# Last layer with 64 experts: each of two lots of tokens gets blocks of its own, and the first lot's blocks stand beside the routing of the second

**Profiler page.** How to read it: one execution, slowest core, us unless ns; L and a number is a source line. 1 busy time by engine, 2 the same in 40 slices (tenths; PEclk the granted TensorE clock), 3 DMA queues, 4 the chain that set the end, 5 groups by cost and what they waited for, 6 DMA issues and landing times.

```text
span 1492.1 us, 26934 instructions
## 1 busy us (share of the span) xinstructions
PE 1081.3 (72%) x10359; PEld 889.5 (60%) x10359; DVE 887.0 (59%) x2382; ACT 526.8 (35%) x1125; POOL 465.1 (31%) x599
## 2 busy tenths in 40 slices
PE   3825723898978978396676378499798898898663
PEld 2714512767668766395565277478577677676452
DVE  5685678774757666232785211176696795787622
ACT  2233523273523635031221155224424325234321
POOL 2021021052722454202315500286062161253114
PEclk9556555898969989598775599799899999999776
DMA  9100000000000000374100388300000000003053
GB/s 305 37 15 1 20 16 7 3 16 1 2 1 15 18 1 2 112 233 153 29 8 26 101 256 261 117 22 22 9 1 2 9 1 9 1 2 123 13 149 85
DMA packets 66286, 82.15 MB, mean 55 GB/s; under 512 B 17704, under 2 KB 53232, under 8 KB 65904
## 3 DMA queue, kind: packets, MB, share of 16 engines
q1 hardware_dynamic: 62064, 72.02, 15.5%
q0 software_dynamic: 4096, 8.40, 1.9%
HBM read 65.06 MB, written 15.34 MB: 54 GB/s over the span
## 4 chain that ended last, share of the span: by engine, by line
PE 49%; DVE 27%; POOL 8%; DMA 7%; issue 5%; ACT 3%; SPq 0%; DVEq 0%; POOLq 0%; ACTq 0%
PE psum L576 40%; PE psum L580 9%; DMA region_a<-e_dram 5%; DVE stats L1566 2%; DVE soft L1984 2%; DVE mx L1987 1%; POOL sorted_dram L2633 1%; POOL region_a L2709 1%; DVE region_b L1566 1%; DVE mv L1570 1%; POOL soft L2568 1%; DVE region_a L1576 1%; POOL region_a L2568 1%; DVE xn L1576 1%; DVE region_b L1885 1%
## 5 line engine op out<-in xcount | busy, mean ns | idle before, releaser
L576 PE MATMUL psum<-xnT,wd 128*128 128x256 f32 x600 | 156.2, 416 | 1.6 <-DVE t_a L2179 1.6
L576 PEld LDWEIGHTS psum<-xnT,wd 128*128 128x128 f32 x600 | 121.3, 209 | 21.0 <-DVE t_a L2179 2.0
L2500 POOL TENSOR_TENSOR veps<-mv,eps 128x2 f32<-128x2 f32 (+1 forms) x52 | 11.5, 221 | 371.7 <-DVE mv L1570 371.3
L580 PE MATMUL psum<-consts,xn 128*128 128x128 f32 x88 | 25.9, 399 | 133.2 <-DVE xn L1576 126.7
L576 PE MATMUL psum<-region_b,region_a 128*128 128x128 f32 (+1 forms) x696 | 94.2, 295 | 18.8 <-DMA region_a<-e_dram 17.7
L580 PE MATMUL psum<-consts,soft 128*128 128x128 f32 x416 | 68.8, 294 | 51.9 <-DVE soft L1791 18.7
L2610 POOL TENSOR_TENSOR region_b<-t_a,t_b 128x256 f32<-128x256 f32 x128 | 92.4, 727 | 43.7 <-DVE t_b L2179 36.6
L576 PEld LDWEIGHTS psum<-region_b,region_a 128*128 128x128 f32 (+1 forms) x696 | 85.0, 205 | 28.1 <-DMA region_a<-e_dram 24.3
L580 PEld LDWEIGHTS psum<-consts,xn 128*128 128x128 f32 x88 | 14.8, 169 | 143.6 <-issue 135.0
L1217 ACT ACTIVATE probsT<-psum 128x512 f32<-128x512 f32 (+1 forms) x130 | 69.2, 557 | 80.0 <-PE psum L580 74.7
L1213 ACT ACTIVATE soft<-soft 128x512 f32<-128x512 f32 (+1 forms) x110 | 66.7, 607 | 83.8 <-POOL soft L2568 59.8
(11 more groups left out here) (463 smaller groups left out, 2776.0 us busy)
## 6 DMA issues: line engine op xcount, KB each, us to landing
region_a<-e_dram SPq DMA_DIRECT2D x39, 514.0 KB, 4.8
region_a<-e_dram SPq DMA_DIRECT2D x19, 768.0 KB, 5.7
wd<-wd_dram SPq DMA_DIRECT2D x1, 4582.0 KB, 24.4
region_b<-e_dram SPq DMA_DIRECT2D x1, 4096.0 KB, 13.3
y_sorted_dram<-region_b SPq DMA_DIRECT2D x58, 64.0 KB, 4.7
region_b<-sorted_dram SPq DMA_DIRECT2D x13, 256.0 KB, 3.1
sorted_dram<-hpad SPq DMA_DIRECT2D x1, 3072.0 KB, 13.3
region_c<-sorted_dram SPq DMA_DIRECT2D x12, 256.0 KB, 3.5
```

The source lines that it names most:

```text
L576: return nc.tensor.matmul(o, l, r, start=start, stop=stop)
L580: return nc.tensor.transpose(o, i, ident[0:n, 0:n])
```

**Old kernel.**

| | us |
|---|---|
| median of 3 runs (1484.8 to 1491.77) | 1488.33 |
| the profiled execution's own time | 1493.93 |
| its span in the profile | 1492.1 |
| busy: PE, DVE, ACT, POOL | 1081.3, 887.0, 526.8, 465.1 |
| mean granted PE clock | 0.818 |

**Reference program.**

```python
    def _L3_ffn_ref(x, gate_w, gate_b, expert_w, expert_b):
        ...
        xt = x.reshape(-1, d)
        logits = xt @ gate_w.T + gate_b
        gates = jax.nn.softmax(logits, axis=-1)
        sel = jnp.argmax(gates, axis=-1)
        order = jnp.argsort(sel)
        xs = xt[order]
        counts = jnp.bincount(sel, length=E).astype(jnp.int32)
        ys = jax.lax.ragged_dot(xs, expert_w, counts)
        ys = ys + expert_b[sel[order]]
        out = jnp.zeros((xt.shape[0], expert_w.shape[-1]), dtype=ys.dtype)
        out = out.at[order].set(ys)
        return out.reshape(b, s, -1)
    ...
    x = x + _L3_ffn_ref(_layernorm(x, axis=-1), L3_ffn_gate_w, L3_ffn_gate_b, L3_ffn_expert_w, L3_ffn_expert_b)
```

**Modification.** The two lots no longer share blocks: the first lot has eleven quads and the second nine (QUADS is 20 instead of 12), and the expert table is made for each lot. The first lot's quads take turns with `choose` and `route_last` of the last group, on steps set by CHOOSE_STEPS and the pauses; ACT evicts both halves of these quads, while the second lot's halves go to ACT and DVE as before. The first lot's rows are loaded as soon as its twelve tiles are scattered. The gathers come in two parts, twelve tiles when the first lot's results are written and four at the end. `route_last` loses the operations that joined the second lot to the first one's blocks. Besides, in the first layer's attention (`l1f`, two rounds of four streams) two of the four masked copies of the queries are made by ACT instead of POOL. ACT's `quads` is the counterpart of PE's and is left out here.

```diff
@@ -48,7 +48,9 @@
 
 BLOCK = 64
 QUAD = TOK // BLOCK
-QUADS = -(-(NSEQ * SEQ // BLOCK + E3 - 1) // QUAD)
+LAST_TOK = TPG * P
+FIRST_QUADS = -(-((NSEQ * SEQ - LAST_TOK) // BLOCK + E3 - 1) // QUAD)
+QUADS = FIRST_QUADS + -(-(LAST_TOK // BLOCK + E3 - 1) // QUAD)
 SLOTS = QUADS * TOK
 QPP = 4
 PASSES = QUADS // QPP
...
+SHARED_EVICTIONS = False
+PART_QUADS = range(0, FIRST_QUADS), range(FIRST_QUADS, QUADS)
+NORM_STEPS, CHOOSE_STEPS = ((3, 5), (0, 1)), ((7, 8, 10), (3, 5, 8))
...
+        def y_reader(part, i):
+
+            return "dve" if i and (part or SHARED_EVICTIONS) else "act"
...
-                yield from pause(7)
+                first, second, third = CHOOSE_STEPS[q == GROUPS - 1]
+                yield from pause(first)
...
+            def table(part):
+                b = R_.claim(pe, 0, (("e3", STREAMS), "block", part), "dve")
+                pe.wait_ge(sig("e_block", 1).sem, part + 1)
+                R_.fill(0, (("e3", STREAMS), "block", part), tr(b[0:1, 0:P], block_expert))
+                yield
+
+            def choose_and_table(q):
+                yield from choose(q)
+                if q >= GROUPS - 2:
+                    yield from pause(3 if q == GROUPS - 2 else 5)
+                    yield from table(q - GROUPS + 2)
...
+            def quads(part):
+                own = PART_QUADS[part]
...
+                def blocks(n, i, columns_of):
+                    g, q = divmod(n, QPP)
+                    b = E_.claim(pe, g, ("y", q, i), y_reader(part, i))
+                    for k in range(4 * i, 4 * i + 4):
+                        ins = mm(b[0:BLOCK, P * (k % 4):P * (k % 4) + P], sortedT[:, q, BLOCK * k:BLOCK * k + BLOCK],
+                                 w3_e[:, bass.ds(columns_of[k], D)])
+                    E_.fill(g, ("y", q, i), ins)
+
+                R_.wait_read(pe, 0, (("e3", STREAMS), "block", part))
...
+                for n in own:
+                    if n + 1 < own.stop:
+                        sorted_turn(n + 1)
...
+                    E_.wait_read(pe, n // QPP, ("T", n % QPP))
+                    blocks(n, 0, columns_of)
+                    yield
+                    blocks(n, 1, columns_of)
+                    yield
...
+            wait_load(pe, "exp3")
+            take_turns(quads(0), choose_and_table(GROUPS - 1))
+            take_turns(quads(1))
...
@@ -1393,8 +1418,10 @@
                 READY = stage("d1", "ready", s)
                 act.wait_ge(READY.sem, READY.at(g, 0))
                 for r in range(4):
-                    own.did(nc.scalar.activation(W.mT[:, r, :], W.t_a[:, 1, :], ACT.Identity, scale=C["headmask"][:, r:r + 1]),
-                            READY if r == 3 else None)
+                    own.did(nc.scalar.activation(W.mT[:, r, :], W.t_a[:, 1, :], ACT.Identity, scale=C["headmask"][:, r:r + 1]))
+                for i in range(2, 4):
+                    own.did(nc.scalar.activation(W.grouped4[i], W.t_a[:, 0, :], ACT.Identity, scale=C["rowgroup_q"][:, i:i + 1]),
+                            READY if i == 3 else None)
                 yield
                 yield from softmax_heads(own, g, t, s, W)
                 evac(D_, own, g, (t, "oT"), W.oT, N2)
...
-                own.did(V.scalar_tensor_tensor(sums3[0][:, E3:], rooms, -1.0 / BLOCK, nb, ALU.mult, ALU.add))
+                own.did(V.tensor_copy(sums3[0][:, E3:], nb))
...
-                if part == 0:
-                    own.did(V.tensor_tensor(mine, mine, per_expert(moved), ALU.add))
-                else:
-                    own.did(V.tensor_tensor(g4[:, :, :], mine, per_expert(rooms), ALU.is_ge))
-                    own.did(V.tensor_tensor(moved, moved, shifts, ALU.subtract))
-                    own.sync()
-                    own.did(V.tensor_tensor(g4[:, :, :], g4[:, :, :], per_expert(moved), ALU.mult))
-                    own.did(V.tensor_tensor(mine, mine, per_expert(shifts), ALU.add))
-                    own.sync()
-                    own.did(V.tensor_tensor(mine, mine, g4[:, :, :], ALU.add))
+                own.sync()
+                own.did(V.tensor_reduce(block_expert, below, AX, ALU.add))
+                own.did(V.tensor_scalar(moved, moved, float(BLOCK), float(TOK * PART_QUADS[part].start), ALU.mult, ALU.add))
+                own.sync()
+                own.did(V.tensor_scalar(block_expert, block_expert, float(E3 - 1), float(D), ALU.min, ALU.mult), sig("e_block", 1))
+                yield
+                own.did(V.tensor_tensor(mine, mine, per_expert(moved), ALU.add))
...
+            def quads(own, part):
+                for n in PART_QUADS[part]:
+                    g, q = divmod(n, QPP)
+                    yield
+                    if y_reader(part, 1) == "dve":
+                        if g > 0:
+                            wait_load(dve, ("y_out", q), g - 1)
+                        b = E_.take(dve, g, ("y", q, 1))
+                        E_.done(own, g, ("y", q, 1), V.tensor_copy(y_blocks[:, q, 512:1024], b[0:BLOCK, :]))
+                    yield
...
-                if q == GROUPS - 2:
-                    yield from route_last(own, 0)
+                if q >= GROUPS - 2:
+                    yield from route_last(own, q - GROUPS + 2)
+                    yield from pause(0 if q == GROUPS - 2 else 2)
+                    yield from table(own, q - GROUPS + 2)
...
+            take_turns(quads(own, 0), choose_last(own, GROUPS - 1))
+            take_turns(quads(own, 1))
...
-                    own.did(G.tensor_scalar(W.grouped4[0], q, rows[:, 0:1], None, ALU.mult), RG)
-                    for i in range(1, 4):
-                        own.did(G.tensor_scalar(W.grouped4[i], q, rows[:, i:i + 1], None, ALU.mult), RG if i == 3 else None)
+                    for i in range(2):
+                        own.did(G.tensor_scalar(W.grouped4[i], q, rows[:, i:i + 1], None, ALU.mult), RG)
...
-            for q in range(QPP):
-                wait_load(pool, ("y_out", q), PASSES - 1)
-            for t in range(TILES):
-                G.indirect_dma_start(y_back[:, t, :], None, y_dram, row_of[t]).then_inc(gathered(t // TPG), 16)
+            for part in range(2):
+                for n in PART_QUADS[part][-QPP:]:
+                    wait_load(pool, ("y_out", n % QPP), n // QPP)
+                for t in range(TILES)[PART_TILES3[part]]:
+                    G.indirect_dma_start(y_back[:, t, :], None, y_dram[0:TOK * PART_QUADS[part].stop, :],
+                                         row_of[t]).then_inc(gathered(t // TPG), 16)
...
+            D_.take(sp, GROUPS - 1, (("l3a", HALVES - 1, 1), "out"))
+            sp.wait_ge(scattered(), 16 * (4 * TILES - TPG))
+            first, last = PART_QUADS
+
+            def keep_going(outs, stop):
+                for n in outs:
+                    if n + QPP + 1 < stop:
+                        load_sorted(n + QPP + 1)
+                    blocks_out(n)
+
+            for n in first[:QPP + 1]:
+                load_sorted(n)
+            keep_going(first[:-1], first.stop)
+            sp.wait_ge(scattered(), 16 * 4 * TILES)
+            for n in last[:QPP]:
+                load_sorted(n)
+            blocks_out(first[-1])
+            load_sorted(last[QPP])
+            keep_going(last, last.stop)
```

More of the change, by code:

```diff
@@ L364, in build @@
         tiles_before = kT[:, 0:5 * E3].rearrange("p (t e) -> p t e", e=E3)
-        rooms, shifts = kT[:, 320:384], kT[:, 384:448]
-        block_expert, begun3, new3, upto3 = (kT[:, 448 + i:449 + i] for i in range(4))
+        block_expert = kT[:, 448:449]
         gate_xT = hpad[:, :, :].rearrange("p s t -> p (s t)")[:, 0:TOK]
@@ L386, in build @@
         experts_of = [mlw1[0:1, 4 * i:4 * i + 4, :].rearrange("p a b -> p (a b)").bitcast(I32) for i in range(2)]
-        block_w = qT[0:1, 0:P].bitcast(I32)
+        block_w = [y_g[:, :, :].rearrange("p j d -> p (j d)")[0:1, 160:256].bitcast(I32), qT[0:1, 0:96].bitcast(I32)]
         oneT = [a[0:E3, :] for a in (kT, oT, ctxT, xnT)]
@@ L1146, in src @@
                     return xn_keep[:, TPG * q + j, :]
-                yield from pause(7)
+                first, second, third = CHOOSE_STEPS[q == GROUPS - 1]
+                yield from pause(first)
                 turn(R_, 0, (t, "xnT", q), src)
-                yield
+                yield from pause(second - first)
                 R_.wait_read(pe, 0, (t, "xnT", q))
                 token_rows(R_, 0, (t, "gate", q), gate_xT, C["gate3"], E3)
-                yield
-                yield
+                yield from pause(third - second)
                 pe.wait_ge(sig("e_chosen", 4).sem, q + 1)
@@ L1160, in choose, with sorted_turn @@
                 yield
[L1162 to L1171, removed]
+            def table(part):
[10 more added lines that the diff above has]
+                own = PART_QUADS[part]
+                def sorted_turn(n):
+                    g, q = divmod(n, QPP)
                     b = E_.claim(pe, g, ("T", q), "act")
@@ L1176, in sorted_turn @@
```

(136 more changed lines are left out.)

**After the run.** Faster: a run takes 1.4% less time than it did.

| | before | changed |
|---|---|---|
| median, us | 1489.91 (4 runs) | 1468.74 (4 runs, 1466.87 to 1470.62) |
| ratio to before | | 0.9863, 95% interval 0.9833 to 0.9894 |
| profiled execution's own time, us | 1493.93 | 1466.87 |
| its span, us | 1492.1 | 1465.1 |
| mean granted PE clock | 0.818 | 0.829 |

The changed kernel is 21 us faster, and the interval of the ratio lies clear of 1.

A forecast was written before the change was run, and what follows sets the result against it. The prediction put the change in the last 95 us, with TensorE bounding the quads. Quads -6.5 us and gathers -15 us made -21.5 us in the tail, masked copies -3 us: 1464 us, range 1457 to 1474.

The forecast's parts named there:

- The gathers: At the kernel's end: twelve of sixteen gathers go beside the second lot's blocks, 12 x 1.25 = 15 us less.
- The overlap: In the tail: eight more quads (21 us), but eleven beside a 30 us wait; quads end at 1455, 6.5 us earlier.
- the routing's chain: Routing of the last four tiles: some steps late, joining operations lost, so its length was taken as unchanged.
- the eleven quads hide beside the routing: First lot: eleven quads of 2.6 us stand beside TensorE's 30 us wait, ending near 1431.5 us with routing's matmuls.
- the second lot's rows land about when the first lot ends: Change of lots: first lot ends near 1431.5 us and the second's rows land at about the same time.
- nine quads then take 23.5 us: Second lot, after its rows land: nine quads take 23.5 us of TensorE, to 1455 us.
- The masked copies: Two of GpSimd's four maskings to ScalarE shorten a queue behind TensorE's 2.64 us wait; two rounds, -3 us.
- Scalar evictions: First lot: ScalarE's three evictions of 0.58 us a quad take 1.7 of 2.6 us, so it should hold.
- The strongest case against: First lot: TensorE stands at unready routing steps or runs at clock 0.50, 4.3 us a quad: 1483 us; no separate chance.

The follow-up runs named there:

- the second execution: The changed kernel unchanged, run and profiled once more beside more runs of the kernel before: 1467.85 us (6 runs), ratio 0.9835, tail 74.3 us.

**Why the prediction was right, and which term was off.**

Forecast were 1464 us and -24.3 us; measured 1468.74 us and -21.2 us, and -23.5 us in a second set of runs (1467.85 against 1491.34). The main cause is in the tail: from the last attention output to the end it takes 74.9 us instead of 92.8, where the forecast had 21.5 us less. Some 14.8 of the 17.9 us are the twelve gathers that no longer stand at the end, 3.2 the earlier last quad. The tail fell 3 to 4 us short of the forecast; that the second set's total meets it within 1 us is luck, since a lead ahead of the tail that the forecast didn't know of made up for it.

- **The gathers, forecast -15 us, hold.** Twelve of sixteen gathers, 1.25 us apart, were said to leave the end. From the last eviction's end to the last add it took 26.4 us before and 11.6 after. The issues of the last series take 15.8 us less, and its last landing comes 1.0 us later. With the split alone undone the tail grew to 88.9 us and the time to 1485.83 us: this one part is worth 14 us or more.

- **The overlap, forecast -6.5 us, is the mis-sized term: -3.2 us** (last eviction 59.7 us after the attention instead of 62.9; 59.1 in the second execution). The forecast put eight more quads into TensorE's work and eleven of them beside its wait for the routing. That the routing's chain would stay as long is right: slots come 21.0 us after the attention, 21.1 before. With the quads behind the routing they came after 17.8 us: interleaving delays the routing by 3.2 us, and the operations that the change removes from it pay for that. That the eleven quads hide beside the routing is right too: with them behind it, and the loads first, the tail was 84.8 us and the time 1480.37 us, 12.5 us over the changed kernel in the same set. Without the turns between the routing's steps the last eviction ended 69.6 us after the attention, 6.7 us later than before.

- **What failed is the step that the second lot's rows land about when the first lot ends, and that nine quads then take 23.5 us.** The first lot's matmuls ended at 1420.2 us, 30.0 us after the attention (forecast: 32.2, of which 3.5 for the routing's matmuls stand in no row; its terms add up to 1431.3 and not 1431.5). It was early in part since a quad takes 2.48 us at full clock and not 2.6. TensorE then stood 3.53 us, the clock of the 8 us from 1422 us on was 0.60, and from the first transpose to the last eviction the nine quads took 26.2 us. Those two, 3.5 and 2.7 us, less the 2.2 us that the first lot was early, are the 3.3 us that miss, within a microsecond. In the variant with the first lot behind the routing and the loads first, whose clock stayed at 1.00 at this place, the same nine quads took 24.6 us, which puts some 1.6 of the 2.7 us down to the slow clock (an estimate: the waits inside the two stretches differ). Part of the wait is the order of one engine's DMA issues: the last scatter was issued 25.3 us after the attention, and the scatters landed 2.3 to 3.4 us after their issue, so by 28.7; the load went out at 29.7, since the sync engine first had to wait for the tenth quad's eviction to issue its store. The Trainium skill, "DMA: Bandwidth & Descriptors", section "Anatomy of one DMA — SWDGE (gpsimd) path", says, in a part on GpSimd's DMAs, that DMA engines do not wait on semaphores and that any such wait happens on the issuing sequencer before dispatch; the trace agrees for the sync engine's, where the load goes out 0.7 us after that store (1419.21 and 1419.89 us). With the loads put ahead of the stores the wait fell to 1.04 us and the last eviction came 1.8 us sooner. The rest of the wait is the load's own time (3.69 us beside stores, 2.85 before).

- **The masked copies, forecast -3 us, gave 3 us, but not the way it was forecast.** Two of GpSimd's four maskings went to ScalarE, to shorten TensorE's wait of 2.64 us in each of two rounds. An addition near the end of the first layer's attention starts at 593.78 us before, 590.66 in the changed kernel and 593.09 with the copies back on GpSimd. That wait fell only from 2.64 to 1.75 us, now for ScalarE, yet each round as a whole gives 2.9 us (a later wait of TensorE fell from 0.88 to 0.16 us); nearly all of the first round's gain is gone by 531 us. 1.5 us of it go between 481 and 488 us, where the same matmuls ran at half clock (sixteen in 1.12 us instead of 0.69), and 1.1 more by 531 us, where the clock was lower too (0.68 instead of 0.83 between 522 and 533 us). All six profiles with the copies on ScalarE show this, the one with them back doesn't. So the 3 us are one round's, and that the forecast's sum for two rounds met them is luck. With the copies back the whole kernel took 1472.29 us, which medians alone do not tell from the changed kernel's 1468.74 and 1467.85.

- **Scalar evictions hold.** ScalarE was busy 13.82 us of 22 with three evictions a quad, and TensorE 21.67 of 22 at full clock.

- **Not forecast, and not explained:** between the first layer's attention and the last attention output the profiles of the changed kernel and of its variants are another 1 to 6 us ahead of the one profile of before. It arises mostly between 640 and 950 us, in the earlier layers' expert stages (some is lost again later), where no instruction of the compute engines changed and TensorE waits for loads of expert weights: one such wait was 1.04 us before, none in the changed kernel and 0.30 with the copies back. About 0.7 us more is the change's own: in the last group's attention a wait of TensorE for VectorE is 4.32 us instead of 4.99, behind the first lot's `route_last`, which lost operations. The last attention output starts between 1390.2 and 1394.8 us in seven profiles and at 1399.3 us in the one of before. The tail and the copies make 21 us, as much as the first difference of medians; whether some of the rest is the change's is open. That the larger `sorted_dram` moves something in those stages was not tried.

The strongest case against, TensorE at half clock or standing at routing steps through the whole first lot (1483 us), did not come: the clock was 1.00 between 1390 and 1422 us.

**What to carry to other kernels.**

A long dependent chain at the end of a kernel is worth filling even at the price of extra work: eight added quads, some 20 us of TensorE, cost less here than the 30 us in which it had mostly waited, at half clock, and the first part's results let its share of a serial tail start early. Of the two, the serial tail was the bigger here (14 us against 3 net of the added quads): count what is issued one by one behind the last result, and move what doesn't need it. At a seam between two parts, look at the order of the engine that issues the DMAs, since a load whose data are there can stand behind a store whose data are not. And time gained in one stage may be lost in the next: look how far a lead lasts, and at the clock where it shrinks.

**What the runs showed of the hardware.**

The clock behind a short wait of TensorE differed. Behind 3.53 us the next 8 us ran at 0.60, with a quad's sixteen matmuls at 3.67 us instead of 1.96. With a wait of 1.04 us and soon another of 1.56 us the mean was still 0.79 over 8 us and the quad took 3.30 us. In another kernel with waits of 0.98 and 1.25 us at the same seam it stayed at 1.00 and the quad took 1.96 us. In the first layer's attention a wait of the same length, 2.17 us, was followed by matmuls at full clock in the kernel before (sixteen in 0.69 us) and at half clock in the changed one (1.12 us), 2.8 us earlier in the run. A forecast should carry a few microseconds for this.

GpSimd's gathers were 1.25 us apart alone and beside the second lot's loads and stores (2.45 between the first two of a series of twelve or sixteen, 1.68 ahead of the last of the changed kernel's four); their landing was later beside other DMAs (median 3.6 us from issue in the changed kernel, 2.5 us with all of them at the end).
